# Attention and feed-forward sandwich on eight cores: products with the values in blocks of three steps instead of two

## What was changed

The products of three steps are issued together, behind the scores and maxima of every third step (steps 0 to 2 behind step 5, steps 3 to 5 behind step 8, and so on); the eight buffers of probabilities of the kernel before are kept. At the end of the loop three products are left instead of two, and the first of them stands before the projection. ScalarE's copy of the accumulator moves from behind the first exponential of step 2 to behind that of step 3.

```diff
@@ ScalarE, the loop over the steps
                         act.activation(prob[:, w % NPROB, pair], ps_s[:, (y - 1) % NS], ACT.Exp, scale=D ** -0.5).then_inc(s_exp, 1)
-                        if (u, pair) == (LAG, 0) and n:
+                        if (u, pair) == (3, 0) and n:
                             take_y(n - 1, ALL)
@@ TensorE, the loop over the steps
                 for entry in maxima_of(n + 2)[u:u + 1]:
                     put(entry)
-                if w % 2 and w > LAG:
-                    product(w - LAG - 1)
-                    product(w - LAG)
+                if w % 3 == 2 and w > 3:
+                    for done in range(w - 5, w - 2):
+                        product(done)
@@ TensorE, behind the loop
+            product(NST * NSUB - 3)
             pe.wait_ge(wp_low, 1)
             project(0, (0, 1))
             put(AT_END[0])
```

## The computation

```python
# attention, x normalised first
scores = einsum('bhqd,bhkd->bhqk', rope(q), rope(k)) / sqrt(hd)
scores = where(causal, scores, -inf)
y = einsum('bhqk,bhkd->bhqd', softmax(scores), v)
y = y + einsum('bhqk,xhkd->bhqd', gating * softmax(adapter_scores), adapter_v)
x = x + layernorm(y @ w_proj.T)
# feed-forward, x normalised first
x = x + layernorm((silu(x @ W_gate.T) * (x @ W_up.T)) @ W_down.T)
```

## Baseline

| | busy us (share of the span) | 100 to 124 us | 124 to 146 us | 146 to 167 us |
|---|---|---|---|---|
| TensorE | 218.3 (92%) | 24.00 | 22.00 | 19.33 |
| VectorE | 153.5 (65%) | 20.21 | 19.00 | 8.30 |
| ScalarE | 118.5 (50%) | 18.16 | 14.18 | 15.38 |
| GpSimd | 74.8 (32%) | 7.11 | 6.41 | 3.47 |

### Its profile

The page is one execution under the profiler, slowest core; times in us unless marked ns, Lnnn a source line. Parts: engine busy times, 40 slices in busy tenths (PEclk is TensorE's granted clock), DMA queues, the critical chain, the costliest instruction groups (busy, mean ns, idle before and its releaser), DMA issues.

```text
span 237.4 us, 4188 instructions; the slowest of 8 cores (232.4 to 237.4 us)
## 1 busy us (share of the span) xinstructions
PE 218.3 (92%) x1600; PEld 160.3 (68%) x1600; DVE 153.5 (65%) x246; ACT 118.5 (50%) x193; POOL 74.8 (32%) x83
## 2 busy tenths in 40 slices
PE   5689999997999999999999999999996789999991
PEld 1368888665877775566666666456746689999980
DVE  7676698474789458687987898351474834524435
ACT  6577661122112336968785666678366336421122
POOL 8736897074000001118204411121125850500002
PEclk9979999999999999999999999999999979999998
DMA  6999375969978530355232100430199600000002
GB/s 146 284 334 311 117 199 178 230 196 180 245 263 233 166 152 2 69 201 200 81 124 89 50 0 4 133 129 9 26 333 305 269 0 0 3 0 0 4 0 88
DMA packets 13696, 31.78 MB, mean 134 GB/s; under 512 B 2184, under 2 KB 5448, under 8 KB 13548
## 3 DMA queue, kind: packets, MB, share of 16 engines
q1 hardware_dynamic: 13676, 31.50, 44.5%
HBM read 25.47 MB, written 5.90 MB: 132 GB/s over the span
## 4 chain that ended last, share of the span: by engine, by line
PE 73%; DVE 9%; ACT 5%; DMA 5%; issue 3%; POOL 3%; SPq 0%; POOLq 0%; DVEq 0%; ACTq 0%
PE ps_gu L1163 13%; PE ps_m L1008 10%; PE ps_s L1039 9%; PE ps_y L1068 9%; PE ps_t L952 8%; PE ps_qk L942 8%; PE ps_d L1172 5%; ACT prob L636 3%; DMA k_parts<-part_l 3%; PE ps_m L1120 3%; DMA xs<-in_x 2%; DVE w_l L815 2%; PE ps_m L1011 2%; DVE rope_t L694 2%; PE ps_m L1019 1%
## 5 line engine op out<-in xcount | busy, mean ns | idle before, releaser
L636 ACT ACTIVATE prob<-ps_s 128x512 f32<-128x512 f32 x96 | 51.3, 603 | 20.9 <-PE ps_s L1039 20.9
L777 DVE TENSOR_REDUCE neg<-ps_m 128x1 f32<-128x1024 f32 x32 | 38.7, 1220 | 12.7 <-PE ps_m L1011 12.4
L507 POOL TENSOR_SCALAR_AFFINE_SELECT prob<-prob 128x512 f32<-128x512 f32 x16 | 10.3, 641 | 92.4 <-ACT prob L636 92.4
L1039 PE MATMUL ps_s<-q_op,k_op 128*128 128x256 f32 (+1 forms) x128 | 34.8, 372 | 1.8 <-ACT prob L636 1.7
L1008 PE MATMUL ps_m<-k_op,q_op 128*128 128x512 f32 x96 | 32.5, 412 | 1.6 <-issue 1.1
L1039 PEld LDWEIGHTS ps_s<-q_op,k_op 128*128 128x128 f32 x128 | 19.2, 191 | 7.0 <-ACT prob L636 4.6
L1068 PE MATMUL ps_y<-prob,v 128*17 128x128 f32 (+1 forms) x480 | 23.9, 324 | 0.0
L774 DVE TENSOR_REDUCE neg<-ps_m 128x2 f32<-128x1024 f32 x16 | 19.6, 1225 | 5.6 <-PE ps_m L1011 5.6
L1008 PEld LDWEIGHTS ps_m<-k_op,q_op 128*128 128x128 f32 x96 | 17.7, 190 | 5.7 <-DVE neg L777 2.2
L449 POOL TENSOR_TENSOR w_l<-w_raw,w_h 128x1536 fp32r<-128x1536 f32 x5 | 17.6, 3536 | 12.2 <-ACT w_h L553 9.4
L895 DVE TENSOR_TENSOR hf<-sl,ps_gu 128x256 f32<-128x256 f32 x11 | 4.6, 420 | 20.9 <-PE ps_gu L1163 20.9
(11 more groups left out here) (161 smaller groups left out, 446.8 us busy)
## 6 DMA issues: line engine op xcount, KB each, us to landing
w_raw<-in_w_ffn SPq DMA_DIRECT2D x11, 768.0 KB, 7.7
k_op<-k_parts SPq DMA_DIRECT2D x24, 256.0 KB, 4.2
xs<-in_x SPq DMA_DIRECT2D x8, 256.0 KB, 6.9
wqk_raw<-in_wqk SPq DMA_DIRECT2D x4, 512.0 KB, 10.3
k_parts<-part_h SPq DMA_DIRECT2D x4, 512.0 KB, 5.1
k_parts<-part_l SPq DMA_DIRECT2D x4, 512.0 KB, 6.5
q_op<-q_parts SPq DMA_DIRECT2D x12, 128.0 KB, 3.8
table<-in_tables SPq DMA_DIRECT2D x1, 1024.0 KB, 11.8
```

What stands on the lines that cost most here:

```text
L636: act.activation(prob[:, w % NPROB, pair], ps_s[:, (y - 1) % NS], ACT.Exp, scale=D ** -0.5).then_inc(s_exp, 1)
L777: nc.vector.tensor_reduce(neg[:, n % 2, which, pair, 1:2], ps_m[:, e % 2].rearrange("p b n -> p (b n)"), axis=AX.X, op=ALU.max, negate=Tru ...
L1039: last = nc.tensor.matmul(to, k_op[n % NBUF][:, pair, j * P:(j + 1) * P], q_op[:, :, PAIRS * n + pair, lo:QW], start=True, stop=True)
```

## Expected

TensorE was taken to set the pace from about 100 to 146 us. Five full groups losing 1.35 us each (6.8 us) plus some 0.7 us at the ends gave about +7.5 us: 248.7 us, range 244.5 to 252.

## Timing with the edit

The kernel now needs 4.0% more time.

The changed kernel takes 250.81 us (median of four runs, 249.37 to 251.93) against 241.28 us (240.66 to 241.65): a ratio of 1.0395, 95% interval 1.0306 to 1.0484. It is slower by about 9.5 us. The profiled execution took 251.85 us, its span is 250.1 us.

A forecast was written before the change was run, and what follows sets the result against it.

The forecast's parts named there:

- The mechanism: In groups with maxima, maxima pass through two PSUM buffers, each 1.14 to 1.2 us on VectorE, so TensorE waits.
- The terms of a full group: Per full group: TensorE waits of 0.5, 0.4, 0.25 and 0.5 us, lost 1.65, saved 0.3, net 1.35 us.
- The saved block: Three blocks of products become two per group of heads, saving about 0.3 us of fixed entry and exit time.
- The late copy of the accumulator: In full groups, the copy behind step 3's exponential on ScalarE leaves the transposed result waiting another 0.5 us.
- the ends: First group, last two (no maxima, blocks of three drain ScalarE's three score buffers) and longer tail: some 0.7 us together.
- The strongest way to the other side: VectorE slack in every group suffices, copy in time; only eight saved blocks at 0.3 us remain, 239 us; faster: chance 0.10.

## Afterwards

### Why the prediction was right, and which terms it missed

The prediction was a slowdown of about 7.5 us, to 248.7 us (244.5 to 252); the kernel took 250.81 us instead of 241.28, about 9.5 us more. The mechanism held in the groups that make maxima, and two steps of the sum failed.

**Main cause.** The products of two steps had stood behind every second maximum and gave VectorE time to read. In blocks of three they leave three maxima and a small entry in a row, and the ring of two PSUM buffers lets TensorE run only two entries ahead. TensorE then waits for VectorE's reductions (1.22 us each) between the blocks, and VectorE waits 1.4 us for TensorE's next maximum behind every second block. Four full groups went from 41.29 to 48.35 us with VectorE's work unchanged, 35.24 and 35.26 us. With four of six reductions cut to 128 of 1024 columns (0.29 us), the other two to 256 (0.43 us), and ScalarE's copy of the accumulator made earlier, the same four groups with the same blocks of three took 40.49 us. With nothing left out and only the transposed maxima put behind the block of products instead of between the second and third maximum, they took 43.78 us. This was the step the prediction rested on, and it held.

A reduction took 1.22, 0.69 and 0.29 us over 1024, 512 and 128 columns, 1.04 ns a column between the ends ((1.22 - 0.29) / 896). The Trainium skill, "VectorE: DVE Perf Modes", section "The perf-mode tier table (the rule you actually need)", has `tensor_reduce` run only at the plain rate, 1x, from SBUF and PSUM alike. The trace agrees in that no length ran at a faster rate: 1.04 ns a column both from 128 to 512 columns and from 512 to 1024.

**The terms of a full group.** The prediction had waits of 0.5 us before the transposed maxima, 0.4 before the third maximum, 0.25 before the fifth and 0.5 before the transposed result; start to start they measure 0.46, 0.55, 0.26 and 0.52, together 1.79 instead of 1.65. The net loss was forecast at 1.35 us a group and is 1.76 (7.06 / 4). Two terms were mis-sized. The saved block was put at 0.3 us; when all waits are gone a group gains about 0.15 (four groups took 41.09 us with blocks of two and reductions of 512 columns, 40.49 with blocks of three and reductions of 128 and 256). And the fifth maximum, starting after a wait, takes about 0.1 us longer than without one (0.58 us against 0.47 from its start to its last piece), which was not counted.

**A step that failed: the waits do not add up.** The late copy of the accumulator was summed as half a microsecond in every full group, 2.5 of the 6.8 us. With the copy made earlier the full groups stayed, 48.28 against 48.35 us: the fifth maximum then waited 0.52 us longer, since VectorE's read of the fourth set that place either way. The sum of waits on the timeline came near (1.79 instead of 1.65 us) only because the waits were laid out one behind the other; as a list of separate causes it was wrong.

**A step that failed: the ends.** The first group, the last two and the longer tail were put at 0.7 us together, and in the last two the cost was to come from blocks of three that drain ScalarE's score buffers. Cut at the first score of each of the eight groups, the five full groups with maxima went from 51.80 to 60.28 us (8.48 more, where 6.8 was forecast), the first group from 9.98 to 9.35, the seventh from 8.39 to 9.14 and the eighth with the tail from 11.02 to 12.15: 1.25 us for the ends. With the copy of the accumulator made earlier the seventh took 8.35 us and the eighth 11.38, about 1.55 us less. So the blocks of three cost nothing in the seventh group, and the copy was what the last two lost by; the 0.36 us that stay in the eighth are not taken apart. The prediction had put that copy into the full groups, where it costs nothing, and left it out of the last ones, where no reduction hides it. That 1.25 is not further from 0.7 is luck.

**The case for a faster kernel.** The strongest way to the other side was that VectorE's slack suffices and only the saved blocks remain, 239 us. VectorE's average slack was real (35.24 of 41.29 us) and did not help, since the ring could not carry it past a block.

### What to carry to other kernels

When two engines pass work through a short ring in program order, count the entries between two stretches in which the producer does something else. Here four entries in a row over a ring of two made the producer keep the consumer's pace, although the consumer was busy only 35.24 of 41.29 us before. Before grouping work to save switches, move the ring's other entries to where the group gives the consumer time; here one small entry moved by a step gave 4.6 of 7.1 us back. No run had a deeper ring, nor that entry moved together with the earlier copy, so whether blocks of three can win with nothing left out stays open. And where several waits stand in a row, remove one and see whether the next grows before adding them up.

### What the runs showed of the hardware

- After a wait on VectorE the fifth maximum (two matmuls of 512 columns, then its mask) took 0.58 us from its start to the start of the mask (122.06 to 122.64 in the changed kernel), where without a wait it took 0.47 (126.15 to 126.62 in the kernel before). The third maximum does not show this as clearly: its first half takes 0.38 us after a wait, and 0.28 or 0.36 without one in the kernel before.
- The attention stretch repeats within 0.1 us from core to core (80.4 to 80.6 us before, 90.2 after), while whole executions of the changed kernel spread over 2.6 us. For a change inside it, that stretch in one profile tells more than a median of runs.
